# Decoder layer: routing weights as 96 stacked bf16 rows, masked maxima in a tile of their own, a new order of the steps and 65 unread products

## What was changed

The routing weights of a token are split in three bf16 parts (high, middle, low), and so are both tables of channel scales. Six pairs of parts are stacked on rows: for the weights high, high, high, middle, middle, low; for the scales high, middle, low, high, middle, high. Each holds 8 rows of a pitch of 16, the rest is zero: 96 rows. The products of rr, is and os take these bf16 rows in place of 8 f32 rows. GpSimd makes the split of the weights in the first three groups, VectorE in the last one. The scales are split once at the start (step cs) and stacked by six transfers (step csd). The masked scores, of which only the maxima are read, are written to a tile of their own and no longer to x2, so they don't wait for the output of the group before to be stored; rc has a tile of its own too. All steps are ordered anew. The counts in UNREAD add up to 65 where they were 150. The normalised outputs (n3) of the first groups stand later in the order.

```diff
-        icf = sb("icf", [E, H], F32)
-        ocf = sb("ocf", [E, H], F32)
+        cs6 = sb("cs6", [RR, 2, H], BF16)
+        masked = sb("masked", [P, 8 * P], BF16)
-        rT = sb("rT", [E, TOK], F32)
+        es = sb("es_parts", [P, GB, 6, PITCH], BF16)
+        er = sb("er", [P, GB, E], F32)
+        rT = sb("rT", [RR, TOK], BF16)
-        rc = at("rc", [P, P], F32, xr)
+        rc = sb("rc", [P, P], F32)
...
+                elif thread == "C" and name == "csd":
+                    sp.wait_ge(cs_split, 4)
+                    for k, c in enumerate((0, 1, 2, 0, 1, 0)):
+                        sp.dma_start(cs6[k * PITCH:k * PITCH + E], cs_parts[:, c]).then_inc(cs_stacked, 16)
...
+            pool.memset(es[:], 0.0).then_inc(ld_zeros, 1)
+            pool.memset(cs6[:], 0.0).then_inc(ld_zeros, 1)
...
+            def split_routes(i, b):
+                rb.wait_emptied(pool, i, "rt", b)
...
+                pool.tensor_copy(es[:, b, 0:3, 0:E], el[:, b, :].rearrange("p (o e) -> p o e", o=1).broadcast_to([P, 3, E])).then_inc(route_split[b], 1)
+                pool.wait_ge(route_split[b], 4 * i + 1)
+                pool.tensor_tensor(er[:, b, :], el[:, b, :], es[:, b, 0, 0:E], ALU.subtract).then_inc(route_split[b], 1)
+                pool.wait_ge(route_split[b], 4 * i + 2)
+                pool.tensor_copy(es[:, b, 3:5, 0:E], er[:, b, :].rearrange("p (o e) -> p o e", o=1).broadcast_to([P, 2, E])).then_inc(route_split[b], 1)
+                pool.wait_ge(route_split[b], 4 * i + 3)
+                pool.tensor_tensor(es[:, b, 5, 0:E], er[:, b, :], es[:, b, 3, 0:E], ALU.subtract).then_inc(route_split[b], 1)
...
+                elif thread == "B" and name == "rt" and i < LAST:
+                    split_routes(i, step[1])
+                elif thread == "C" and name == "cs":
+                    pool.wait_ge(ld_cs, 32)
+                    pool.tensor_copy(cs_parts[:, 0], cs_raw[:]).then_inc(cs_split, 1)
...
-                    act.activation(rT[:, tokens(step[1])], pb_bank(i, *step)[0:E, 0:P], ACT.Copy).then_inc(*rb.is_empty(i, *step))
+                    act.activation(rT[:, tokens(step[1])], pb_bank(i, *step)[0:RR, 0:P // 2].bitcast(BF16), ACT.Copy).then_inc(*rb.is_empty(i, *step))
...
-                    for k in range(GB):
-                        if earlier("ctx", k, place):
-                            dve.wait_ge(c_third[k], earlier("ctx", k, place))
...
-                    unread = x2[:, b, :].bitcast(BF16)
                     if g > 1:
                         rb.wait_emptied(dve, i, "s", b, g - 2)
-                    if i > 0:
-
-                        dve.wait_ge(out_stored[b], 16 * i)
+                    elif b > 0 or i > 0:
+                        rb.wait_emptied(dve, *((i, "s", 0) if b > 0 else (i - 1, "s", 1)), HT - 2 + g)
...
-                        last = dve.tensor_tensor_reduce(unread[:, part * P:(part + 1) * P], pb_bank(i, *step)[:, r * P:(r + 1) * P], mraw[:], -1.0, -LOWEST,
+                        last = dve.tensor_tensor_reduce(masked[:, part * P:(part + 1) * P], pb_bank(i, *step)[:, r * P:(r + 1) * P], mraw[:], -1.0, -LOWEST,
...
+                    if i == LAST:
+                        dve.tensor_copy(es[:, b, 0:3, 0:E], el[:, b, :].rearrange("p (o e) -> p o e", o=1).broadcast_to([P, 3, E])).then_inc(route_split[b], 1)
...
-                    rb.wait_emptied(pe, i, "rt", b)
-                    pe.transpose(dst[0:E, 0:P], el[:, b, :], idf[:]).then_inc(*rb.is_full(i, *step))
+                    pe.wait_ge(route_split[b], 4 * i + 4)
+                    pe.transpose(dst[0:RR, 0:P // 2].bitcast(BF16), es[:, b].rearrange("p c e -> p (c e)"), idb[:]).then_inc(*rb.is_full(i, *step))
...
-                        last = pe.matmul(dst[:, k * P:(k + 1) * P], icf[:, kt * P:(kt + 1) * P], rT[:, tokens(b)], start=k == 0, stop=True,
+                        last = pe.matmul(dst[:, k * P:(k + 1) * P], cs6[:, 0, kt * P:(kt + 1) * P], rT[:, tokens(b)], start=k == 0, stop=True,
                                          skip_group_check=True)
...
-                    pe.matmul(dst[:], rT[:, tokens(step[1])], ocf[:], start=True, stop=True).then_inc(*rb.is_full(i, *step))
+                    pe.matmul(dst[:], rT[:, tokens(step[1])], cs6[:, 1, :], start=True, stop=True).then_inc(*rb.is_full(i, *step))
```

More of the change, by code:

```diff
@@ L30 @@
 NPART = 3
+PITCH = 16
+RR = 6 * PITCH
 SR = 6 * HD
@@ L55 @@
 ORDER = steps("""
[L56 to L75, removed]
@@ L111 @@
-    B3.is:0,0 B3.is:0,1 B3.rl:1 B3.os:0 B3.rt:1 B3.ff:0,0 B3.rr:1 B3.is:1,0 B3.is:1,1 B3.os:1 B3.ff:0,1 B3.ff:1,0
+    C0.w:0 C0.w:1 C0.w:2 C0.w:3 C0.w:4 B0.cp:0 C0.cs A0.xt:0 C0.sign C0.small A0.xt:1 C0.ow C0.vs B0.cp:1 A0.q:0
+    A0.q:1 A0.ldq:0 A0.v:1 A0.q:2 A0.q:3 A0.ldk:0 A0.ldk:1 A0.ldq:1 A0.v:0 A1.xt:0 A1.xt:1 C0.swt:2 A1.q:0 B0.ctx:0
+    A1.q:1 C0.vb A0.s:0,0 A0.s:0,1 A0.s:0,2 A0.s:0,3 C0.swt:3 C0.swt:1 C0.swt:0 A0.s:0,4 A0.s:0,5 A0.s:0,6 A0.s:0,7
+    A0.s:1,0 A0.s:1,1 C0.csd A0.mt:0 A0.s:1,2 C0.rows A0.s:1,3 A0.s:1,4 A0.s:1,5 A0.s:1,6 A0.s:1,7 A0.st:0,0
@@ new lines @@
+    A0.st:0,1 A0.st:0,2 A0.pv:0,0 A0.st:0,3 A0.pv:0,1 A0.st:0,4 A0.mt:1 A0.pv:0,2 A0.pv:0,3 A0.st:0,5 A0.st:0,6
+    A0.pv:0,4 A0.st:0,7 A0.ot:0,0 A0.pv:0,5 A0.pv:0,6 A0.pv:0,7 A0.st:1,0 A0.st:1,1 A0.ot:0,1 A0.st:1,2 A0.pv:1,0
+    A0.st:1,3 A0.ct:0 A0.st:1,4 A0.pv:1,1 A0.pv:1,2 A0.pv:1,3 A0.xb A0.st:1,5 A1.ldq:0 B0.ctx:1 A0.op:0 A0.st:1,6
+    A0.pv:1,4 A0.pv:1,5 B0.ldc:0 A0.st:1,7 A0.n1:0 A1.ldq:1 A0.lc A0.ot:1,0 C0.mask A0.pv:1,6 A0.pv:1,7 B0.xt:0
+    B0.ldx:0 A0.ot:1,1 A1.q:2 A0.ct:1 A1.q:3 A1.ldk:0 A1.ldk:1 A0.op:1 A0.n1:1 A1.v:1 B0.s:0,0 B0.s:0,1 B0.s:0,2
@@ new lines @@
+    B0.s:0,3 B0.ldc:1 B0.s:0,4 B0.s:0,5 B0.xt:1 B0.s:0,6 B0.s:0,7 A1.v:0 A1.s:0,0 B0.mt:0 A1.s:0,1 A1.s:0,2 A1.s:0,3
+    A1.s:0,4 A1.s:0,5 A1.s:0,6 B0.sd:0,0 B0.sd:0,1 B0.sd:0,2 A1.s:0,7 B0.ldx:1 B0.st:0,0 B0.st:0,1 B0.sd:0,3
+    B0.sd:0,4 A1.s:1,0 B0.st:0,2 A1.s:1,1 A1.s:1,2 A1.xb B0.st:0,3 B0.sd:0,5 B0.sd:0,6 B0.st:0,4 A1.s:1,3 A1.s:1,4
+    A1.s:1,5 B0.pv:0,0 A1.mt:0 B0.st:0,5 B0.sd:0,7 B0.st:0,6 A1.s:1,6 A1.s:1,7 B0.ot:0,0 B0.st:0,7 B0.s:1,0 A2.xt:0
+    B0.pv:0,1 B0.s:1,1 A1.st:0,0 A1.st:0,1 A1.mt:1 B0.ot:0,1 A1.st:0,2 A1.pv:0,0 A1.st:0,3 B0.s:1,2 B0.n2:0
@@ new lines @@
+    A1.st:0,4 A1.lc B1.cp:0 A1.pv:0,1 A1.pv:0,2 A1.pv:0,3 A1.st:0,5 B0.s:1,3 B0.s:1,4 A1.st:0,6 A1.st:0,7 A1.pv:0,4
+    A1.pv:0,5 A1.st:1,0 B1.ctx:0 B1.ldc:0 B0.cx:0 B0.s:1,5 A1.st:1,1 A1.pv:0,6 B0.s:1,6 B0.rl:0 A1.pv:0,7 A1.st:1,2
+    B0.rt:0 A1.ot:0,0 B0.s:1,7 B0.sd:1,0 B0.sd:1,1 A1.pv:1,0 A1.st:1,3 A1.ot:0,1 A2.xt:1 A1.pv:1,1 A1.pv:1,2
+    A1.pv:1,3 A1.st:1,4 B0.mt:1 A1.ct:0 A2.q:0 B0.rr:0 B0.st:1,0 B0.st:1,1 B0.sd:1,2 B0.sd:1,3 A2.q:1 A2.ldq:0
+    B0.st:1,2 B0.st:1,3 B0.is:0 A1.op:0 A1.n1:0 B0.os:0 A1.pv:1,4 B0.sd:1,4 B0.sd:1,5 B0.pv:1,0 B0.st:1,4 B0.ff:0
@@ new lines @@
+    B0.st:1,5 A1.st:1,5 B1.xt:0 A1.st:1,6 B0.sd:1,6 B0.sd:1,7 A2.q:2 A1.st:1,7 B0.n3:0 B0.st:1,6 B0.ot:1,0 B0.st:1,7
+    B1.ldx:0 A2.q:3 A2.ldk:0 B0.pv:1,1 A1.pv:1,5 A1.pv:1,6 A1.pv:1,7 A2.ldk:1 B0.ot:1,1 A1.ot:1,0 A1.ot:1,1 A2.v:0
+    B0.n2:1 B1.s:0,0 B1.s:0,1 A1.ct:1 B0.cx:1 B1.s:0,2 B1.s:0,3 B1.s:0,4 B1.cp:1 A1.op:1 B0.rl:1 B1.s:0,5 B0.rt:1
+    A2.lc B1.s:0,6 B1.s:0,7 A2.s:0,0 A2.ldq:1 A2.v:1 B0.rr:1 A1.n1:1 A2.s:0,1 B1.mt:0 B0.is:1 A2.s:0,2 A2.s:0,3
+    B1.xt:1 B1.sd:0,0 B1.ctx:1 B1.sd:0,1 A2.s:0,4 A2.s:0,5 B1.sd:0,2 B1.st:0,0 A2.s:0,6 B1.st:0,1 B1.ldx:1 B1.sd:0,3
@@ new lines @@
+    B1.st:0,2 A2.s:0,7 B1.sd:0,4 B1.ldc:1 A2.s:1,0 A2.s:1,1 B1.st:0,3 B1.sd:0,5 A2.s:1,2 B1.st:0,4 A2.s:1,3
+    B1.pv:0,0 A2.mt:0 A2.s:1,4 B1.st:0,5 A2.xb B0.os:1 A2.s:1,5 A2.s:1,6 A2.s:1,7 B0.ff:1 B1.sd:0,6 B1.sd:0,7
+    B1.st:0,6 B1.st:0,7 B1.ot:0,0 B1.pv:0,1 B1.s:1,0 B2.cp:0 B1.s:1,1 A2.st:0,0 A2.st:0,1 A2.st:0,2 B1.ot:0,1
+    A2.pv:0,0 A2.st:0,3 A3.xt:0 A3.xt:1 B1.n2:0 B1.s:1,2 A2.pv:0,1 A2.st:0,4 A2.pv:0,2 A2.pv:0,3 B1.s:1,3 A2.st:0,5
+    A2.pv:0,4 A2.st:0,6 A2.st:0,7 A2.mt:1 B2.ctx:0 B1.cx:0 A2.pv:0,5 B1.s:1,4 B1.s:1,5 B1.rl:0 A2.pv:0,6 A2.pv:0,7
@@ new lines @@
+    B1.rt:0 B1.s:1,6 B1.s:1,7 A2.st:1,0 A2.st:1,1 A2.ot:0,0 A2.ot:0,1 B1.rr:0 A2.st:1,2 B1.sd:1,0 B2.ldc:0 B1.mt:1
+    B1.is:0 B1.os:0 A2.ct:0 B0.n3:1 A3.q:0 B1.st:1,0 B1.sd:1,1 B1.sd:1,2 B1.sd:1,3 A2.op:0 A2.n1:0 B1.st:1,1
+    B1.st:1,2 B1.st:1,3 B1.sd:1,4 A3.q:1 B1.sd:1,5 B1.st:1,4 B1.pv:1,0 A2.pv:1,0 A2.st:1,3 B2.xt:0 B2.ldx:0
+    B1.st:1,5 B1.ff:0 B1.sd:1,6 B1.sd:1,7 A2.pv:1,1 A2.pv:1,2 A2.pv:1,3 A3.ldq:0 A2.st:1,4 B1.ot:1,0 A2.st:1,5
+    B1.st:1,6 B1.st:1,7 A3.q:2 B1.pv:1,1 A2.pv:1,4 A2.pv:1,5 B2.cp:1 A2.st:1,6 A2.st:1,7 A3.ldq:1 B1.ot:1,1 B1.n2:1
@@ new lines @@
+    A3.q:3 A3.ldk:0 A2.pv:1,6 A2.pv:1,7 A2.ot:1,0 B1.cx:1 A3.ldk:1 B2.s:0,0 A2.ot:1,1 B2.s:0,1 B2.s:0,2 A3.v:1
+    B2.s:0,3 A2.ct:1 B1.rl:1 B2.s:0,4 B1.rt:1 B2.s:0,5 B1.n3:0 B2.s:0,6 A2.op:1 B2.s:0,7 B1.rr:1 A2.n1:1 A3.v:0
+    A3.s:0,0 B2.mt:0 B1.is:1 A3.s:0,1 A3.s:0,2 B2.ctx:1 B2.xt:1 A3.s:0,3 B2.ldc:1 A3.s:0,4 B1.os:1 B1.ff:1 B2.sd:0,0
```

(65 more changed lines are left out.)

49 lines of the change are left out of this document (10 added, 39 removed), and 13 rows, old and new, of the table UNREAD.

## The computation

```python
x = layernorm(x + attn(x) @ ow + ob)              # q, k, v = x @ qkvw + qkvb
x = layernorm(x + xattn(x, ctx, ctx, mask))       # softmax(q k / 4 + mask) v
routing = softmax(x @ gate_w.T)                   # [tokens, 8]
in_scale, out_scale = routing @ in_cs, routing @ out_cs   # [8, 512] each
x = layernorm(x + (x * in_scale @ sign(weight).T * out_scale + bias))
```

## Baseline

| What | Before |
|---|---|
| Median time of 3 runs | 356.28 us (354.99 to 358.32) |
| Profiled execution, span | 354.9 us |
| TensorE busy (93%) | 330.6 us |
| VectorE busy (70%) | 250.1 us |
| ScalarE busy (54%) | 191.6 us |
| GpSimd busy (37%) | 132.1 us |
| Mean granted TensorE clock, first 50 us | 0.93 |
| Mean granted TensorE clock, 50 to 300 us | 1.00 |
| Mean granted TensorE clock, 325 to 355 us | 0.77 |

### Profiler output for the unedited kernel

The page is one execution under the profiler, slowest core; times in us unless marked ns, Lnnn a source line. Parts: engine busy times, 40 slices in busy tenths (PEclk is TensorE's granted clock), DMA queues, the critical chain, the costliest instruction groups (busy, mean ns, idle before and its releaser), DMA issues. The chain is left out here.

```text
span 354.9 us, 7999 instructions
## 1 busy us (share of the span) xinstructions
PE 330.6 (93%) x2835; PEld 242.5 (68%) x2835; DVE 250.1 (70%) x839; ACT 191.6 (54%) x387; POOL 132.1 (37%) x214
## 2 busy tenths in 40 slices
...
GB/s 269 369 162 175 246 217 5 100 208 179 235 161 36 14 35 173 229 170 144 166 86 17 28 171 163 210 155 85 134 7 37 2 166 111 85 6 0 3 0 59
DMA packets 26360, 42.77 MB, mean 121 GB/s; under 512 B 7469, under 2 KB 18361, under 8 KB 24017
## 3 DMA queue, kind: packets, MB, share of 16 engines
...
## 5 line engine op out<-in xcount | busy, mean ns | idle before, releaser
L752 ACT ACTIVATE pa<-bank_a 128x512 f32<-128x512 f32 x64 | 35.9, 601 | 15.0 <-PE bank_a L1206 13.4
L981 DVE CUSTOM_DVE_ANT_0 x<-bank_b,mraw 128x128 bf16<-128x128 f32 x192 | 42.2, 284 | 1.0 <-PE bank_b L1264 0.8
L890 DVE TENSOR_REDUCE nma<-bank_a 128x4 f32<-128x512 f32 x64 | 40.5, 681 | 1.6 <-PE bank_a L1189 1.2
L1095 PE MATMUL bank_a<-xH,wH 128*128 128x256 f32 x128 | 36.9, 289 | 0.6 <-DVE xL L871 0.6
L1096 PE MATMUL bank_a<-xL,wH 128*128 128x256 f32 x128 | 36.0, 281 | 0.0
L1097 PE MATMUL bank_a<-xH,wL 128*128 128x256 f32 x128 | 35.9, 281 | 0.0
L758 ACT ACTIVATE pb<-bank_b 128x512 f32<-128x512 f32 x54 | 30.0, 603 | 6.6 <-PE bank_b L1275 3.7
L881 DVE SCALAR_TENSOR_TENSOR qr<-bank_a,bqk,qkp 128x256 f32<-128x256 f32 x32 | 14.0, 478 | 24.7 <-ACT qkp L723 24.7
L628 POOL TENSOR_TENSOR qkp<-qr,qkp 128x512 bf16<-128x512 f32 x16 | 18.6, 1166 | 32.1 <-DVE qkp L886 32.1
L723 ACT ACTIVATE qkp<-bank_a,bqk 128x256 bf16<-128x256 f32 x32 | 13.4, 471 | 29.9 <-PE bank_a L1097 27.1
L743 ACT ACTIVATE bank_b<-mT 128x512 f32<-128x512 f32 x48 | 27.8, 608 | 2.4 <-DVE x2T L1051 1.1
...
## 6 DMA issues: line engine op xcount, KB each, us to landing
...
```

Of the source, the lines that this page charges most:

```text
L752: act.activation(pa[:, n % NP, :], pa_bank(i, *step)[:], ACT.Exp, scale=HD ** -0.5).then_inc(*ra.is_empty(i, *step))
L890: dve.tensor_reduce(nma[:, b, 4 * j:4 * j + 4], pa_bank(i, *step)[:].rearrange("p (m t) -> p m t", m=KT), AX.X, ALU.max, negate=True).then ...
L981: last = dve.tensor_tensor_reduce(unread[:, part * P:(part + 1) * P], pb_bank(i, *step)[:, r * P:(r + 1) * P], mraw[:], -1.0, -LOWEST, ALU ...
L1095: pe.matmul(dst, lh, rh, start=kt == 0, stop=False)
```

## Expected

The prediction took TensorE to bound the kernel where the change acts. Savings of 4.7 + 2.3 + 2 = 9.0 us off 356.3 us gave 347.3 us, 80% between 339.5 and 355.5.

## Timing with the edit

The kernel now needs 2.3% more time.

The change made the kernel slower: 365.12 us median (361.71 to 366.39) against 356.03 us (354.99 to 358.32), a ratio of 1.0234 with a 95% interval of 1.0172 to 1.0297: slower, though not surely by as much as 2%. Medians are over all runs, while ratios and intervals leave out the runs of the slower of two states, so the two can differ by some tenths of a per cent. The profiled execution spans 364.1 us, against 354.9 us before.

A forecast was written before the change was run, and what follows sets the result against it.

The forecast's parts named there:

- the new order and the freed waits on x2 together 2 us: Whole kernel: 85 fewer unread products, the new order and masked scores no longer waiting on x2 save 2 us together.
- the step on the middle: First three groups: TensorE busy 47.81 of 50 us, so two thirds of the routing saving there counts as time, 4.7 us.
- the routing products' saving: Input-scale and output-scale products save 4.2 us each, the eight transposes perhaps 1 us: about 9.5 us of TensorE.
- The split of the routing weights: Last group: four dependent small VectorE operations for each sequence, each near 0.07 us, cost 1.2 us with their waits.
- 2.3 us net in the last group: Last group: cheaper scale products save 3.5 us over the chain, less 1.2 us for the split.
- The strongest way to the other side: Last 55 us: fewer filler products lower the clock, costing 20 us, ending near 367 us; chance of slower overall 0.10.

## Looking back

### Why the prediction was wrong

The prediction said 347.3 us; 365.12 us was measured, 9.1 us slower than before instead of 9.0 us faster.

**The main cause: the order of the opening.** TensorE's first transpose of attention outputs came at 79.4 us instead of 65.3 us: 14.1 us late, more than the whole loss of 9.2 us in the span, and 12.5 us of it is idle time. Two delays of nearly the same length did it. On VectorE, which works in order, all low parts of the weights stand ahead of the parts of x: TensorE idled 12.8 us for them (3.1 us before), and the first query product started at 24.9 us instead of 15.7 us. On GpSimd the transfer and split of the scale tables stand ahead of the low parts of the output weights (ow) and of the third parts of the first queries, which were made at 37.9 us instead of 22.9 us. With GpSimd's and ScalarE's steps (the splits of ow and of the scale tables, the signs) moved back and VectorE's left, the first score product started at 58.5 us in place of 59.0 us and the kernel took 366.95 us, no gain; with the first steps put back as well it took 357.33 us, where the kernel before took 356.96 us beside it. This last edit brought 9.6 us by the medians (about 7 us by the ratios to the kernel before, 1.0236 and 1.0038). The first steps alone, with GpSimd's as in the change, were not tried.

The step of the prediction that failed is "the new order and the freed waits on x2 together 2 us" (x2 is the tile that held the masked scores): it took the new order for a small gain, and put the longer opening at nothing. With the opening moved back the kernel gained 7.8 us (365.12 to 357.33 us): so much the order of the opening cost, where the prediction had the new order among what brings 2 us. What the freed waits on x2 bring was not measured by itself. It is not the only miss: 357.33 us is still 10.0 us above the forecast of 347.3 us and outside its range, and the step on the middle failed too.

**The middle.** The prediction counted two thirds of the routing products' saving in the first three groups as time, 4.7 us, because TensorE was busy 47.81 of 50 us there. The saving in the routing products' own busy time was real and larger than said: 22.2 to 8.5 us over the kernel, 13.7 us where 9.5 us was predicted, since the 64 and 16 records of f32 products are only 32 and 8 products. But the middle stretch, from the first transpose of attention outputs to the last plain score product of the last group, took 187.4 us against 187.3 us, and 184.5 to 188.0 us in the three runs with the opening moved back. In it the routing products took 5.9 us less and the unread ones 14.1 us less, 20.0 us together. Of these, 11.1 us went to the other products, which took longer: the mean granted clock was 0.94 where it had been 1.00, and an estimate from that (0.06 x 187.4 = 11.2 us) is as large. The other 8.9 us became idle time. TensorE's waits there for the bf16 parts of the cross-attention's maxima grew from 0.5 to 2.4 us, those for the self-attention's maxima from 0.5 to 2.6 us. Without the unread products TensorE had been busy 165.6 of the 187.3 us before, 88%, and not the 96% that the prediction read in one stretch of 50 us. How much of the lost saving is the clock's and how much lies with waits that a full clock would have kept was not separated.

**The split of the routing weights.** The prediction charged it 1.2 us in the last group and nothing elsewhere. In the last group its four operations, 0.17 us each where the prediction took 0.07 us from a piece of the chain of waits, take 0.9 us for each sequence, 1.8 us together. Elsewhere it costs what the order lets it: with the new code in the old order the kernel took 372.90 us, and TensorE waited 9.5 us for the splits and up to 6.2 us at once for maxima that stood behind the split of the scale tables. The new order puts other work in between, and TensorE's wait for the routing parts is 0.7 us. So the new code needs an order made for it; what else the new order brings or costs behind the opening was not taken apart.

**The end.** The prediction gave 2.3 us net in the last group. The last stretch, behind the last plain score product, became 5.0 us shorter, so the sign held and the size was more than double. How much of it comes from the products and how much from the order was not taken apart.

**The clock.** The strongest way to the other side was named as a falling clock over the last 55 us, ending near 367 us. The time came out close to that, but not in that way: the last 55 us ran at a mean granted clock of 0.95, against 0.84 before, and the last 30 us at 0.96 against 0.77. That the time came near 367 us is chance. The clock fell earlier instead, to 0.85 in the opening and 0.94 in the middle (0.95 and 1.00 before). With 22 unread products more at three places in the middle the kernel took 356.28 us against 357.14 us without them, no clear difference; but the clock over the middle only went from 0.94 to 0.95, so this does not bound what the low clock costs in all.

**What stays open.** With the opening moved back further still, so that the first score product starts at 45.6 us, the kernel takes 357.14 us (356.94 us before), not the 350 us that was expected. Its first transpose of attention outputs still comes at 71.9 us, 6.6 us behind the kernel before; those microseconds lie between the first score product and that transpose, 26.3 us where it had been 21.2 us. There TensorE was busy 22.5 us at a mean granted clock of 0.81, against 18.4 us at 1.00 before, so 4.0 of the 5.1 us are busy time, for 232 products where there had been 220. The lower clock is one candidate. The other is the new table, which has all scores of the second sequence ahead of the first exponentials' products. Neither was tried by itself.
